# Order of the work inside a dense step of a four-layer graph network: halves of a product, logarithms, small products

### What is the reference?

```python
def _layernorm(x, axis=-1, eps=1e-05):
    m = jnp.mean(x, axis=axis, keepdims=True)
    v = jnp.var(x, axis=axis, keepdims=True)
    return (x - m) / jnp.sqrt(v + eps)
# layer 0 and 1: h = max(layernorm(x), 0); x = x + elu(messages + bias) ; x = x + messages
# layer 2: h = max(layernorm(x), 0); y = messages + h
#          x = x + (y - mu) * rsqrt(var + eps) * gamma + beta
# layer 3: h = max(layernorm(x), 0); every node also has an edge to itself
#          o = mean over heads of (h @ W3) messages + bias
#          x = x + max(ln_gamma * (o - mu) * rsqrt(var + eps) + ln_beta, 0) + h
```

### What does the change do?

Four orders change inside a dense step. PE transposes block n-1 before it forms the product of block n-2 (it was the other way round), and forms that product bank by bank, each bank waiting for its own half of Q and reporting itself. ACT takes the logarithms and exponentials of the statistics first, and the squares, with the logarithm and exponential that follow them, as its last work of a chunk, in c0 behind the layer's exp and relu; in the a-stages the scaling of rows also moves up to follow the copy. DVE computes the small products nm2 and nm3 at the start of a chunk; its scaling of Q moves behind the statistics of block n, and the last addition goes in two halves, each freeing one bank.

```diff
--- before.py
+++ after.py
@@ semaphores and the store of a step @@
-                sp.wait_ge(e_out, d + 1)
+                sp.wait_ge(e_free, 2 * d + 2)
...
@@ DVE: the old dense_dve_step is removed, its operations stand in the order of the listing above @@
+    def dense_dve_small(dve, ph, c):
+        for t1, t2 in steps(ph, c):
+            ok2, d2 = at(t1, 2)
+            on1, n1 = at(t2, 1)
+            if ok2:
+                dve.wait_ge(d_r2, d2 + 1)
+                dve.scalar_tensor_tensor(SM["nm2"][:, d2 % 4, :], MV["u"][:, d2 % 4, :, 0], -1.0, SM["r2"][:, d2 % 4, :],
+                                         ALU.mult, ALU.mult).then_inc(d_nm2, 1)
+            if on1:
+                dve.wait_ge(e_r3, n1 + 1)
+                dve.scalar_tensor_tensor(SM["nm3"][:, n1 % 4, :], MV["3"][:, n1 % 4, :, 0], -1.0, SM["r3"][:, n1 % 4, :],
+                                         ALU.mult, ALU.mult).then_inc(e_nm3, 1)
+
     def dense_dve_first(dve, ph, c):
         for t1, t2 in steps(ph, c):
+            ok0, d0 = at(t1, 0)
+            ok1, d1 = at(t1, 1)
+            ok2, d2 = at(t1, 2)
+            on0, n0 = at(t2, 0)
+            on2, n2 = at(t2, 2)
+            on3, n3 = at(t2, 3)
+            if ok0 and "c0" not in BY_POOL[ph]:
+                first_bias(dve, d0)
+            if ok1:
+                dve.wait_ge(d_u, d1 + 1)
+                for g in range(G):
+                    last = dve.bn_stats(BN["u"][:, d1 % 2, g, :], UU[d1 % 4][:, g, :])
+                last.then_inc(d_bnu, 1)
+            if ok0:
+                dve.wait_ge(d_x1, d0 + 1)
+                for g in range(G):
+                    last = dve.bn_stats(BN["x"][:, d0 % 2, g, :], UU[d0 % 4][:, g, :])
+                last.then_inc(d_bnx, 1)
+            if ok1:
+                dve.wait_ge(d_bnu, d1 + 1)
+                for g in range(G):
+                    last = dve.bn_aggr(MV["u"][:, d1 % 4, g, :], BN["u"][:, d1 % 2, g, :])
+                last.then_inc(d_mu, 1)
+            if ok0:
+                dve.wait_ge(d_bnx, d0 + 1)
+                for g in range(G):
+                    last = dve.bn_aggr(MV["x"][:, d0 % 4, g, :], BN["x"][:, d0 % 2, g, :])
+                last.then_inc(d_mx, 1)
+            if ok1:
+                dve.wait_ge(d_mu, d1 + 1)
+                dve.scalar_tensor_tensor(SM["s2"][:, d1 % 4, :], MV["x"][:, d1 % 4, :, 1], EPS, MV["u"][:, d1 % 4, :, 1],
+                                         ALU.mult, ALU.add).then_inc(d_s2, 1)
+            if ok0:
+                dve.wait_ge(d_mx, d0 + 1)
+                dve.tensor_scalar(SM["nm1"][:, d0 % 4, :], MV["x"][:, d0 % 4, :, 0], -1.0, None, ALU.mult).then_inc(d_nm1, 1)
+            if on0:
+                dve.wait_ge(e_ld[n0 % 4], (n0 // 4) * 16 + 16)
+                for g in range(G):
+                    last = dve.bn_stats(BN["3"][:, n0 % 2, g, :], X3[n0 % 4][:, g, :])
+                last.then_inc(e_bn, 1)
+            if on3:
+                dve.wait_ge(e_r5, n3 + 1)
+                for g in range(G):
+                    last = dve.scalar_tensor_tensor(QF[:, g, :], QF[:, g, :], SM["r5"][:, n3 % 4, g:g + 1],
+                                                    be3b[:, :], ALU.mult, ALU.add)
+                    if g % 2:
+                        last.then_inc(e_o, 1)
+            if on0:
+                dve.wait_ge(e_bn, n0 + 1)
+                for g in range(G):
+                    last = dve.bn_aggr(MV["3"][:, n0 % 4, g, :], BN["3"][:, n0 % 2, g, :])
+                last.then_inc(e_m, 1)
+            if on3:
+                dve.wait_ge(e_xh, n3 + 1)
+                o = O[n3 % 3]
+                for h in range(2):
+                    two = slice(2 * h, 2 * h + 2)
+                    dve.wait_ge(e_o, 2 * n3 + h + 1)
+                    dve.scalar_tensor_tensor(o[:, two, :], QF[:, two, :], 0.0, o[:, two, :], ALU.max, ALU.add).then_inc(e_free, 1)
+            if ok2 and "xb" not in BY_POOL[ph]:
+                both_biases(dve, d2)
+            if on2 and "xh" not in BY_POOL[ph]:
+                plus_h(dve, n2)
...
@@ ACT @@
-                at_least(act, e_q, n2 - 1)
+                at_least(act, e_q, 2 * n2 - 2)
...
@@ -635,49 +640,52 @@
                     last = act.activation(UU[d0 % 4][:, g, :], UU[d0 % 4][:, g, :], ACT.Relu,
                                           bias=SM["nm1"][:, d0 % 4, g:g + 1])
                 last.then_inc(d_u, 1)
-            if on2:
-                act.wait_ge(e_q, n2 + 1)
-                for g in range(G):
-                    last = act.activation(Q[:, g, 0:F], Q[:, g, 0:F], ACT.Square, accum_out=SM["ss5"][:, n2 % 4, g:g + 1])
-                last.then_inc(e_sq, 1)
             if ok1:
                 act.wait_ge(d_s2, d1 + 1)
                 act.activation(SM["lg2"][:, d1 % 4, :], SM["s2"][:, d1 % 4, :], ACT.Ln, bias=epsc[:, 1:2]).then_inc(d_l2, 1)
-            if on2:
-                act.wait_ge(e_sq, n2 + 1)
-                act.activation(SM["lg5"][:, n2 % 4, :], SM["ss5"][:, n2 % 4, :], ACT.Ln, bias=epsc[:, 0:1],
-                               scale=1.0 / F).then_inc(e_l5, 1)
+            if on0:
+                act.wait_ge(e_m, n0 + 1)
+                act.activation(SM["lg3"][:, n0 % 4, :], MV["3"][:, n0 % 4, :, 1], ACT.Ln, bias=epsc[:, 0:1]).then_inc(e_l3, 1)
             if ok1:
                 act.wait_ge(d_l2, d1 + 1)
                 act.activation(SM["r2"][:, d1 % 4, :], SM["lg2"][:, d1 % 4, :], ACT.Exp, scale=-0.5).then_inc(d_r2, 1)
             if on0:
-                act.wait_ge(e_m, n0 + 1)
-                act.activation(SM["lg3"][:, n0 % 4, :], MV["3"][:, n0 % 4, :, 1], ACT.Ln, bias=epsc[:, 0:1]).then_inc(e_l3, 1)
-            if on2:
-                act.wait_ge(e_l5, n2 + 1)
-                act.activation(SM["r5"][:, n2 % 4, :], SM["lg5"][:, n2 % 4, :], ACT.Exp, scale=-0.5).then_inc(e_r5, 1)
-            if on0:
                 act.wait_ge(e_l3, n0 + 1)
                 act.activation(SM["r3"][:, n0 % 4, :], SM["lg3"][:, n0 % 4, :], ACT.Exp, scale=-0.5).then_inc(e_r3, 1)
-    def dense_pe(te, ph, c):
+    def dense_act_squares(act, ph, c):
         for t1, t2 in steps(ph, c):
             on2, n2 = at(t2, 2)
             if on2:
-                te.wait_ge(e_ut, n2 + 1)
-                at_least(te, e_out, n2)
-                for half_q in range(2):
-                    te.matmul(Q[:, 2 * half_q:2 * half_q + 2, :], ones3[:, :], bc3[:, :], start=True, stop=False)
                 for g in range(G):
-                    last = te.matmul(Q[:, g, :], U3T[n2 % 2][:, g * P:(g + 1) * P], WW3[:, :], start=False, stop=g % 2 == 1)
-                last.then_inc(e_q, 1)
+                    if g % 2 == 0:
+                        act.wait_ge(e_q, 2 * n2 + g // 2 + 1)
+                    last = act.activation(Q[:, g, 0:F], Q[:, g, 0:F], ACT.Square, accum_out=SM["ss5"][:, n2 % 4, g:g + 1])
+                last.then_inc(e_sq, 1)
+                act.wait_ge(e_sq, n2 + 1)
+                act.activation(SM["lg5"][:, n2 % 4, :], SM["ss5"][:, n2 % 4, :], ACT.Ln, bias=epsc[:, 0:1],
+                               scale=1.0 / F).then_inc(e_l5, 1)
+                act.wait_ge(e_l5, n2 + 1)
+                act.activation(SM["r5"][:, n2 % 4, :], SM["lg5"][:, n2 % 4, :], ACT.Exp, scale=-0.5).then_inc(e_r5, 1)
+
+    def dense_pe(te, ph, c):
+        for t1, t2 in steps(ph, c):
             on1, n1 = at(t2, 1)
+            on2, n2 = at(t2, 2)
             if on1:
                 te.wait_ge(e_u3, n1 + 1)
                 at_least(te, e_ut, n1)
                 for g in range(G):
                     last = te.transpose(BK[5][:, g * P:(g + 1) * P], U3[n1 % 2][:, g, :], ident[:, :])
                 last.then_inc(e_pt, 1)
+            if on2:
+                te.wait_ge(e_ut, n2 + 1)
+                for h in range(2):
+                    at_least(te, e_free, 2 * n2 - 1 + h)
+                    te.matmul(Q[:, 2 * h:2 * h + 2, :], ones3[:, :], bc3[:, :], start=True, stop=False)
+                    for g in (2 * h, 2 * h + 1):
+                        last = te.matmul(Q[:, g, :], U3T[n2 % 2][:, g * P:(g + 1) * P], WW3[:, :], start=False, stop=g % 2 == 1)
+                    last.then_inc(e_q, 1)
     def phase_a(l, ph):
@@ callers: each stage's DVE body (a, c, relations) @@
                     c = k * 4 + j
+                    dense_dve_small(dve, ph, c)
...
@@ a-stages, ACT body @@
-                    dense_act(act, ph, c, ("turned",))
+                    dense_act(act, ph, c, ("turned", "scaled"))
...
-                    dense_act(act, ph, c, ("scaled",))
+                    dense_act(act, ph, c, ("rows",))
...
-                    dense_act(act, ph, c, ("rows",))
+                    dense_act_squares(act, ph, c)
```

(5 more changed lines are left out.)

### What does the profiler show before the change?

One profiled execution on the slowest core, in us unless ns is written; L12 is line 12 of the kernel. 1 busy time (PEld: TensorE's weight loads), 2 busy tenths in 40 slices (PEclk: granted clock), 3 DMA queues, 4 the chain that ended last, 5 costly groups with the idle time before them and its releaser, 6 DMA issues. The chain is left out here.

```text
span 4446.4 us, 49551 instructions
## 1 busy us (share of the span) xinstructions
PE 3004.6 (68%) x9349; PEld 1530.8 (34%) x9349; DVE 3240.6 (73%) x11392; ACT 2354.9 (53%) x7912; POOL 2222.9 (50%) x2011
## 2 busy tenths in 40 slices
PE   1666662445554798635555566759899979929997
PEld 1333331222222333223333334434444434404443
DVE  3767775777777687777777666658999964359997
ACT  0555551555555687625555466555555656504443
POOL 1766660333333666412222455545555557608887
PEclk8777775566666899857776676669999989959998
DMA  1444442544444455435555444335555545539997
GB/s 38 135 124 130 128 126 83 151 137 137 138 140 136 137 157 147 142 98 167 160 168 164 144 130 125 120 109 157 162 162 156 165 137 172 157 120 337 339 331 242
DMA packets 659687, 690.18 MB, mean 155 GB/s; under 512 B 92763, under 2 KB 451086, under 8 KB 659381
## 3 DMA queue, kind: packets, MB, share of 16 engines
q1 hardware_dynamic: 621748, 611.43, 44.5%
q0 software_dynamic: 37632, 75.59, 6.3%
HBM read 486.12 MB, written 202.18 MB: 155 GB/s over the span
## 5 line engine op out<-in xcount | busy, mean ns | idle before, releaser
L672 PE MATMUL Q<-WW,U3T 128*128 128x256 f32 x1568 | 615.7, 561 | 0.0
L641 ACT ACTIVATE Q<-Q 128x128 f32<-128x128 f32 x784 | 207.6, 265 | 714.8 <-PE Q L672 714.8
L739 POOL DMA_INDIRECT ARENA<-T,GDST x392 | 397.4, 1014 | 267.6 <-DVE STS L858 123.9
L670 PE MATMUL Q<-bc,ones 3*128 3x512 bf16 x392 | 166.8, 518 | 501.6 <-DVE O L564 501.6
L672 PEld LDWEIGHTS Q<-WW,U3T 128*128 128x128 f32 x1568 | 420.2, 281 | 212.4 <-issue 132.8
L498 POOL TENSOR_TENSOR UU<-UU,g2b 128x512 f32<-128x512 f32 x90 | 113.9, 1266 | 738.7 <-ACT UU L619 730.2
L619 ACT ACTIVATE UU<-UU,SMnm,SMr 128x128 f32<-128x128 f32 x784 | 321.1, 482 | 80.5 <-DVE SMnm L520 80.5
L504 POOL TENSOR_TENSOR O<-X,U 128x512 f32<-128x512 f32 x189 | 241.4, 1277 | 224.9 <-ACT U L627 128.7
L627 ACT ACTIVATE U<-X,SMnm,SMr 128x128 f32<-128x128 f32 x784 | 321.1, 484 | 5.4 <-DVE SMnm L524 5.3
L635 ACT ACTIVATE UU<-UU,SMnm 128x128 f32<-128x128 f32 x784 | 249.4, 390 | 103.1 <-DVE SMnm L556 102.7
L993 PE MATMUL BK<-ARENA,CC 128*128 128x512 f32 x392 | 241.3, 701 | 89.3 <-ACT ARENA L922 89.1
(11 more groups left out here) (288 smaller groups left out, 8259.8 us busy)
## 6 DMA issues: line engine op xcount, KB each, us to landing
ARENA<-AL SPq DMA_DIRECT2D x296, 256.0 KB
ARENA<-T SPq DMA_DIRECT2D x294, 256.0 KB, 5.3
T<-ARENA SPq DMA_DIRECT2D x196, 256.0 KB, 2.9
T<-UU SPq DMA_DIRECT2D x196, 256.0 KB, 3.4
X<-T SPq DMA_DIRECT2D x196, 256.0 KB, 4.5
X<-in_x_dram SPq DMA_DIRECT2D x195, 256.0 KB
out_dram<-O SPq DMA_DIRECT2D x195, 256.0 KB, 3.3
ARENA<-AL SPq DMA_DIRECT2D x392, 64.0 KB
```

What stands on the lines that cost most here:

```text
L641: last = act.activation(Q[:, g, 0:F], Q[:, g, 0:F], ACT.Square, accum_out=SM["ss5"][:, n2 % 4, g:g + 1])
L672: last = te.matmul(Q[:, g, :], U3T[n2 % 2][:, g * P:(g + 1) * P], WW3[:, :], start=False, stop=g % 2 == 1)
L739: pool.indirect_dma_start(out=SR[b][:, g, :], out_offset=None, in_=source, in_offset=bass.IndirectOffsetOnAxis(ap=index[:, c * G + g:c * G ...
```

### How fast was the old version?

| | before |
|---|---|
| device time, median of 3 (lowest to highest) | 4457.94 us (4453.45 to 4472.09) |
| profiled execution, its own time / its span | 4448.22 us / 4446.4 us |
| busy share of the span: PE, DVE, ACT, POOL | 68%, 73%, 53%, 50% |
| mean granted TensorE clock, share of full speed | 0.792 |
| PE product L672, count, busy, mean of one | 1568, 615.7 us, 561 ns |
| PE bias into Q L670 | 392, 166.8 us, 518 ns |
| ACT squares L641 | 784, 207.6 us, 265 ns |
| ACT scaled rows L619 and L627, each | 784, 321.1 us, 482 and 484 ns |
| DVE scaling of Q L541 | 784, 219.7 us, 349 ns |
| PE transposes L679 and ACT copy L615, in c0 (timeline) | 1.06 us and 0.57 us |
| idle of ACT before L641, put down to PE L672 | 714.8 us in 190 waits |
| idle of PE before L670, put down to DVE L564 | 501.6 us in 123 waits |

### What was predicted before the run?

Where the change acts, no engine was taken to be full; a ring of waits sets the step. Gains of 123 us (c0), 49 (c1) and 35 (a2) sum to 207, less some 20 given back: 4270 us, range 4140 to 4400.

### Faster or slower?

Change in run time: -7.3%.

The changed kernel takes 4133.94 us (median of 4, 4129.02 to 4143.43), the kernel before 4458.23 us beside it: a ratio of 0.927, 95% interval 0.9244 to 0.9297, so 7.3% or 324 us faster. Forecast were 4270 us and a range down to 4140 us; the gain was 1.7 times the forecast one.

A forecast was written before the change was run, and what follows sets the result against it.

The forecast's parts named there:

- a ring through DVE's last addition: c0: DVE's addition frees Q, then PE's product, ACT's squares and the layer's exponential, for which DVE waits; step 14.53 us.
- The estimate of 9.5: c0: DVE's own work per step, 14.53 us less 4.15 us and about 1 us of waits, some 9.5 us.
- the 1 us before the negated mean: c0: about 1 us a step, subtracted with the 4.15 us wait to get DVE's own work.
- 123 us and 49 us: Gains: c0 from 14.5 to about 11.7 us over 44 steps, 123 us; c1 1 us from 49 steps, 49 us.
- The new ring: c0: closes as transposes precede the product; squares, logarithm, exponential, copy, scaled rows, transposes, bias and product, near 11.5 us.
- I count nothing there, nor for a1 and a3: Relations, where DVE is nearly full, and a1 and a3: no gain counted.
- 35 us gained in a2: a2: about 0.8 us gained from each of 44 steps, 35 us.
- the 20 us given back for waits that fit badly: Whole kernel: some 20 us taken off the 207 us gain for badly fitting waits of the new order.
- The forecast way to a slower kernel: New ring plus small products add 1 us per step in a2, c1, relations; c0 gains 1.5; about 4530 us; slower 0.06.

### Why was the prediction wrong: right ring, wrong size, two stages left out?

**The main cause.** The gain comes in the main from one order on ACT: the squares of Q, which wait for PE's product, no longer stand in front of the factors and the layer's exponential that DVE waits for. With that order alone, and nothing else changed, the old kernel took 4110.44 us, 347 us less than before (0.9232, interval 0.9213 to 0.925) and 24 us less than with the whole change. DVE's wait for the layer's exponential, 158 us in c0 and 4.15 us in a single step, went with it, and c0 fell by 148 us; DVE's wait for ACT's factors fell by 105 us in c1 and by 67 in a2, and these stages by 113 and 73. With the whole change but the squares at their early place, the kernel took 4791.74 us. The other parts together add in some places and take away in others.

**Right: what bound c0.** The prediction read a ring through DVE's last addition, the product, the squares and the layer's exponential, with DVE full for only some 9.5 of 14.53 us, and said the change takes the exponential out of it. The step of c0 fell to 10.9 us, the mean of all 48 from 13.6 to 10.2 us (650 and 491 us), and DVE ended busy 485 of 491 us, 10.1 us a step. The estimate of 9.5 had left out the 1 us before the negated mean as a wait; in the trace it is the negated mean itself, which took 1.16 us beside POOL, and such time did not leave: over c0 the negated mean fell from 48 to 9 us, but another small product rose from 8 to 24 and an addition from 37 to 51. By the Trainium skill ("Perfetto Trace Analysis", Identifying the Most-Contended Engine) the engine with the highest occupancy is to be optimized first. In c0 that was DVE, at 483 of 650 us, but the 159 us came from an order on ACT with DVE's busy time unchanged; only since then, at 99%, is DVE the limit there.

**Size too small in c0 and c1.** Forecast were 123 us and 49 us, measured 159 and 78. The sum took c0's step from 14.5 to 11.7 us, 44 times. From scan to scan it fell from 14.0 to 10.6 us in the mean of the 41 chunks that hold a last addition into the output, and the 7 chunks without one, which the sum left out, fell from 10.6 to 8.2 us. (The step counts of the stages add up to 200, four more than the 196 blocks, since a block passes through four depths.) In c1 the sum took 1 us a step, and 11.5 became 9.9. The new ring, from the last squares over copy, scalings, transposes and product, was put at 11.5 us; it measured 10.9 us in a full step of c0. That the ring exists was right: with the product first again on PE, which opens it, c1 fell from 475 to 430 us and the whole kernel to 4079.16 us. About half of these 45 us are DVE's wait for the squares' factor, 22 us; the other half are instructions of DVE that became shorter because fewer of them met POOL's. In c0 the same edit won 2 us, since DVE was full.

**Failed step: "I count nothing there, nor for a1 and a3"; a0 was not counted either.** a0 gave 65 us, a1 31 and the relations 12. The ring rests on the second half of the dense job, and a0 has no step of it, so the sum passed it by. But the diff also moves ACT's scaling of rows up in the a-stages, ahead of copies that wait for PE: in a0 DVE waited up to 3.8 us in a chunk for those rows, 110 us in all, and afterwards not at all. With that move alone undone a0 went back from 729 to 793 us and a1 from 476 to 528, and the kernel took 4206.58 us. In the relations it was DVE's small products: with them back behind the chunk's first work, the relations took 597 us again and DVE was busy 558 us in them, not 541, in one profile, though the whole kernel took as long.

**Failed step: 35 us gained in a2.** a2 lost 23 us. With the squares last alone it gained 73, so the term was too small and the rest of the change took 96 us back. 41 of them are the same moved scaling: in a2 it delays the copy of the gathered rows, for which PE waited 174 us in the changed kernel, 88 before, and 80 with the scaling back at its place. PE's order is not the rest, since with the product first again a2 was 532 us, against 527; nor are DVE's small products, since with them back a2 was 528. What remains, some 54 us, lies with the rest of DVE's new order or with the parts together; no kernel tried it, and it stays open.

**How the terms add up.** The forecast gain was 188 us, that of the profiled executions 319. Between them stand a0 (65 us), a1 (31), c0 (36), c1 (29) and the relations (12) and the 20 us given back for waits that fit badly, less a2 (58) and the end (4).

**The halves and the small products.** The prediction gave the halves no term. With PE and ACT waiting for all of Q the changed kernel lost 132 us, spread over c0, c1, a2 and relations. In c0 and for a third of c1 the loss shows as DVE's busy time for the same work, in the rest of c1 and in a2 as its wait for the squares' factor. That the halves are worth this only because the transposes and DVE's late addition have made the ring long is my reading, not shown; the kernel with the squares last alone has no halves and is faster than both. The Trainium skill ("PSUM — Partial Sum Buffer", Summary) asks that a reader of PSUM uses another bank, or at least another quadrant, than the running matmul; the trace after shows such an overlap, squares of the first bank from 904.24 to 904.77 us and product of the second from 904.66. The forecast way to a slower kernel, through DVE held up by the small products at a chunk's start, did not come: with them at their old place the time was 4133.36 us against 4133.94.

### What carries over to other kernels?

On an engine that runs in program order, put the instruction that waits longest for another engine last, behind everything that a third engine waits for; then check each stage that the diff touches, also those without the bottleneck that you found. When several orders change at once, try each alone as well as undone: halves that were worth 132 us inside the new order were not needed with the main move alone, and the main move alone was 24 us faster than the whole. Once a ring is open, the engine behind it can be full, as DVE was in c0 (485 of 491 us), and a further edit of the ring was worth 2 us there. But busy time is not all work: part of DVE's was time in which its instructions ran long beside POOL's, and an order can change that too.

### What did the runs show of the hardware?

Additions and small products on DVE take longer while POOL works beside it. In the step of c0 at 902 us after the change, POOL's addition L504 takes 1.71 us, its median being 1.27 us, DVE's addition L593 takes 1.17 us, its median being 0.69 us, and a product of 128x4 numbers takes 1.22 us, its median being 0.156 us:

```profile
902.50 1.17 DVE L593 TENSOR_TENSOR UU<-UU,X 128x512 f32<-128x512 f32 x1
...
903.07 1.71 POOL L504 TENSOR_TENSOR O<-X,U 128x512 f32<-128x512 f32 x1
...
903.59 1.22 DVE L512 SCALAR_TENSOR_TENSOR SMnm<-MVu,SMr 128x4 f32<-128x4 f32 x1
```

The small product ends with POOL's addition (904.81 and 904.78 us). Over the whole execution, 56 of the 196 products L512 took 0.42 us or more; all 56 ran beside an addition of POOL and ended within 0.04 us of its end, and of the other 140 one ran beside any. In c1 these products took 27 us in the changed kernel, where they took 6.6 us before and 16 with the product first again on PE; the additions L593 52 us, where they took 27 and 38.

The Trainium skill ("GPSIMD Engine Reference", Key points) says that POOL shares its SBUF interfaces with DVE and contends with DVE instructions that have two SBUF inputs; the additions and products above have two, so the trace agrees. The changed kernel has more such overlaps: POOL's L504 rose from 1277 to 1403 ns in the mean.
